# A fused two-layer kernel: the first batch's front of the mix stage moved into the last attention pass

### What is the reference?

```python
x = L0_attn_x
xn = _layernorm(x, axis=-1)
x = x + _L0_attn_ref(xn, Wq, Wk, Wv) + _L0_ffn_ref(xn, gate_w, w1, w2)
xn = _layernorm(x, axis=-1)
x = x + _L1_attn_ref(xn, ...) + _L1_ffn_ref(xn, weight, bias)

# _L1_attn_ref, for each batch
xz = jnp.einsum('bld,ed->ble', hidden_states, in_proj_w)
x, z = jnp.split(xz, 2, axis=-1)
u = jax.nn.silu(conv(x) + conv1d_b)           # causal, 4 taps per channel
x_dbl = jnp.einsum('bld,rd->blr', ut, x_proj_w)   # 16 dt rows, 16 B rows, 16 C rows
delta = jax.nn.softplus(jnp.einsum('blr,dr->bld', dt_low, dt_proj_w) + dt_proj_b)
h = exp(delta * A) * h + delta * B * u        # over the 512 tokens; y = sum over states of h * C
y = y + ut * D_param
return jnp.einsum('bld,ed->ble', y * jax.nn.silu(z), out_proj_w)

# _L1_ffn_ref
xq, xs = _mx_quantize(x2); wq, ws = _mx_quantize(w2)
out = (xq * xs) @ (wq * ws).T + bias
```

### Which lines change?

The first front inside the last attention pass.

The front of batch 0 is issued at fixed steps of the last attention pass: gather, weighing, root, and the rounding to the grid on GpSimd; statistics, block maxima, and the copies of the turned tokens on VectorE; the normalising and the final SiLU on ScalarE; the turn, the x projection and the projection to 48 rows on TensorE. For this batch the x projection is made once, without taps, and VectorE adds the four taps from PSUM, with a new constant `conv_c`. In the mix block the first piece is then preceded by the step projection, the softplus, the z projection, the tap products for the later batches and the rounding of the final weights. Buffers and semaphores that both blocks use are allocated once, by `front_room`: the input projection's taps lie where the experts' `w1` was, `u` where `w2` was, and tokens, rows and normalised values lie in the 32 tiles of `xn_sb`. On GpSimd the gathered rows of batches 0 and 1 are weighed by `tensor_scalar`, which ScalarE did before.

```diff
+FRONT_LOADS = 6
+FRONT_STATS = 28
+FRONT_ACT = {"normalise": 22, "step": 27}
+FRONT_PE = {"turn": 23, "x": (25, 26, 28, 30)}
...
+                    else:
+                        load_front()
                     for g in range(2, GROUPS):
                         place_maxima(b, g)
+
+                def load_front():
+                    for dst, src in ((fr["in_x"][:, :, TAPS - 1, :], io["in_proj_t"].rearrange("(k p) c -> p k c", p=P)[:, :, 0:DI]),
+                                     (fr["conv_c"][:, :, :], io["conv_c"]), (fr["conv_b"][:, :, :], io["conv_b"]), (fr["x_w"][:, :, :], io["x_proj_t"]),
+                                     (fr["rows_w"][2 * NS:, :], io["dt_proj_t"]), (fr["dt_b"][:, :, :], io["dt_b"])):
+                        sp.dma_start(dst, src).then_inc(fr["loaded"], 16)
+                    sp.wait_ge(xn_copied, BATCH)
+                    for f in range(XS):
+                        sp.dma_start(fr["x2"][:, f, :, :], io["x1"][f]).then_inc(fr["x1_loaded"][f], 16)
...
+                def gather(f):
+                    nc.gpsimd.tensor_copy(fr["slot_cur"][:, :], sb["slot"][:, f * TT:(f + 1) * TT])
+                    nc.gpsimd.tensor_copy(fr["gate_cur"][:, :], sb["gate"][:, f * TT:(f + 1) * TT]).then_inc(fr["slot_ready"], 1)
+                    pool.drain()
+                    for t in range(TT):
+                        nc.gpsimd.indirect_dma_start(fr["e_rows"][:, t, :], None, io["expert_out"],
+                                                     bass.IndirectOffsetOnAxis(fr["slot_cur"][:, t:t + 1].bitcast(U32), 0)).then_inc(fr["e_gathered"], 16)
+
+                def front(g):
+                    e_rows, xn, absmax, step = fr["e_rows"], fr["xn"], fr["absmax"], fr["xn_step"]
+                    blocks = lambda t: t.rearrange("p t (n c) -> p (t n) c", c=QB)
+                    n = TT * NBLK
+                    if g == 1:
+                        nc.gpsimd.memset(fr["neg_half"][:, :], -0.5)
+                        nc.gpsimd.memset(fr["eps"][:, :], EPS)
+                        for i, value in enumerate((-1.0, -2.0 ** -22, 1.5 * 2.0 ** 20)):
+                            nc.gpsimd.memset(fr["shifts"][:, i:i + 1], value)
+                        pool.wait_ge(e_stored, EXPERTS * TILES * 16)
+                        gather(0)
+                    if g == 2:
+                        pool.wait_ge(fr["e_gathered"], TT * 16)
+                        for t in range(TT):
+                            nc.gpsimd.tensor_scalar(e_rows[:, t, :], e_rows[:, t, :], fr["gate_cur"][:, t:t + 1], None, ALU.mult)
+                        pool.drain()
+                        pool.wait_ge(fr["x1_loaded"][0], 16)
+                        nc.gpsimd.tensor_tensor(fr["x2"][:, 0, :, :], fr["x2"][:, 0, :, :], e_rows[:, :, :], ALU.add).then_inc(fr["x2_ready"], 1)
+                        rstd, shift, moments = fr["rstd"], fr["shift"], fr["moments"]
+                        pool.wait_ge(fr["moments_ready"], 1)
+                        nc.gpsimd.tensor_tensor(rstd[:, :], moments[:, :, 1], fr["eps"][:, :], ALU.add)
+                        pool.drain()
+                        nc.gpsimd.tensor_tensor(rstd[:, :], rstd[:, :], fr["neg_half"][:, :], ALU.pow)
+                        nc.gpsimd.tensor_scalar(shift[:, :], moments[:, :, 0], -1.0, None, ALU.mult)
+                        pool.drain()
+                        nc.gpsimd.tensor_tensor(shift[:, :], shift[:, :], rstd[:, :], ALU.mult).then_inc(fr["rstd_ready"], 1)
+                    if g == 3:
+                        pool.wait_ge(fr["xt_done"], KD)
+                        pool.wait_ge(fr["scale_ready"], 1)
+                        nc.gpsimd.tensor_tensor(blocks(xn), blocks(xn), fr["inv_scale"][:, :].unsqueeze(2).broadcast_to([P, n, QB]),
+                                                ALU.mult).then_inc(fr["scaled"], 1)
+                        gather(1)
+                        pool.wait_ge(fr["step_scaled"], 1)
+                        for other, op in ((fr["nudge"], ALU.add), (step, ALU.add), (step, ALU.subtract)):
+                            nc.gpsimd.tensor_tensor(xn[:, :, :], xn[:, :, :], other[:, :, :], op)
+                            pool.drain()
+                        nc.gpsimd.tensor_tensor(blocks(xn), blocks(xn), absmax[:, :, 0].unsqueeze(2).broadcast_to([P, n, QB]),
+                                                ALU.mult).then_inc(fr["quant_ready"], 1)
...
+                def front(n):
+                    step = fr["xn_step"]
+                    if n == FRONT_ACT["normalise"]:
+                        act.wait_ge(fr["rstd_ready"], 1)
+                        for t in range(TT):
+                            r = nc.scalar.activation(fr["xn"][:, t, :], fr["x2"][:, 0, t, :], ACT.Identity, scale=fr["rstd"][:, t:t + 1],
+                                                     bias=fr["shift"][:, t:t + 1])
+                        r.then_inc(fr["xn_ready"], 1)
+                    if n == FRONT_ACT["step"]:
+                        act.wait_ge(fr["step_ready"], 1)
+                        nc.scalar.activation(step[:, :, :], step[:, :, :], ACT.Relu, bias=fr["shifts"][:, 0:1])
+                        act.drain()
+                        nc.scalar.activation(fr["nudge"][:, :, :], step[:, :, :], ACT.Identity, scale=-2.0 ** -22, bias=fr["shifts"][:, 1:2])
+                        nc.scalar.activation(step[:, :, :], step[:, :, :], ACT.Identity, scale=1.5 * 2.0 ** 20,
+                                             bias=fr["shifts"][:, 2:3]).then_inc(fr["step_scaled"], 1)
+
+                def front_end():
+                    act.wait_ge(u_conv, DC)
+                    for c in range(0, DC, 2):
+                        r = nc.scalar.activation(fr["u"][:, c:c + 2, :], fr["u"][:, c:c + 2, :], ACT.Silu)
+                    r.then_inc(fr["u_ready"], 1)
+                    act.wait_ge(fr["xp_done"], 1)
+                    nc.scalar.activation(fr["x_rows"][:, :], ps[0:2 * NS + DTR, ST[0], :], ACT.Copy).then_inc(fr["rows_copied"], 1)
...
+                def front_statistics():
+                    dve.wait_ge(fr["x2_ready"], 1)
+                    for t in range(TT):
+                        nc.vector.bn_stats(fr["stats"][:, t, :], fr["x2"][:, 0, t, :])
+                    dve.drain()
+                    for t in range(TT):
+                        r = nc.vector.bn_aggr(fr["moments"][:, t, :], fr["stats"][:, t, :])
+                    r.then_inc(fr["moments_ready"], 1)
+
+                def front_scale():
+                    absmax = fr["absmax"][:, :, 0]
+                    dve.wait_ge(fr["xn_ready"], 1)
+                    nc.vector.tensor_reduce(absmax, fr["xn"].rearrange("p t (n c) -> p (t n) c", c=QB), AX.X, ALU.max, apply_absolute_value=True)
+                    dve.drain()
+                    nc.vector.tensor_scalar(absmax, absmax, 1.0 / GRID_MAX, 1e-30, ALU.mult, ALU.max)
+                    dve.drain()
+                    nc.vector.reciprocal(fr["inv_scale"][:, :], absmax).then_inc(fr["scale_ready"], 1)
+                    for k in range(KD):
+                        dve.wait_ge(fr["xt_done"], k + 1)
+                        nc.vector.tensor_copy(fr["xn_t"][:, k, :], ps[:, S0 + k, :]).then_inc(fr["xt_copied"], 1)
+                    dve.wait_ge(fr["scaled"], 1)
+                    nc.vector.tensor_scalar(fr["xn_step"].bitcast(I32), fr["xn"].bitcast(I32), 0x7F800000, None,
+                                            ALU.bitwise_and).then_inc(fr["step_ready"], 1)
+
+                def convolve(c):
+                    to, taps = fr["u"][:, c, :], fr["conv_c"]
+                    x = ps[:, S0 + c % 2, :]
+                    dve.wait_ge(fr["loaded"], FRONT_LOADS * 16)
+                    dve.wait_ge(u_raw, c + 1)
+                    nc.vector.tensor_scalar(to, x, taps[:, c, TAPS - 1:TAPS], fr["conv_b"][:, c, :], ALU.mult, ALU.add)
+                    for s in range(1, TAPS):
+                        dve.drain()
+                        r = nc.vector.scalar_tensor_tensor(to[:, s:], x[:, 0:SEQ - s], taps[:, c, TAPS - 1 - s:TAPS - s], to[:, s:],
+                                                           ALU.mult, ALU.add)
+                    r.then_inc(u_conv, 1)
...
+                        if n == FRONT_STATS and not more:
+                            front_statistics()
                     finish(1)
 
                     if more:
                         rope(b + 1, 0)
+                    else:
+                        front_scale()
+                        convolve(0)
+                        convolve(1)
                     finish(2)
                     if more:
                         rope(b + 1, 1)
+                    else:
+                        convolve(2)
+                        convolve(3)
                     finish(3)
...
+                def front(n):
+                    if n == FRONT_PE["turn"]:
+                        pe.wait_ge(s_reduced, 2 * ALL * BATCH)
+                        pe.wait_ge(fr["xn_ready"], 1)
```

(169 more changed lines are left out.)

63 lines of the change are left out of this document (18 added, 45 removed).

### What did one profiled run look like?

The page is one execution under the profiler, slowest core; times in us unless marked ns, Lnnn a source line. Parts: engine busy times, 40 slices in busy tenths (PEclk is TensorE's granted clock), DMA queues, the critical chain, the costliest instruction groups (busy, mean ns, idle before and its releaser), DMA issues. The chain is left out here.

```text
span 2075.2 us, 22191 instructions
## 1 busy us (share of the span) xinstructions
PE 1676.9 (81%) x6664; PEld 750.3 (36%) x6664; DVE 1507.7 (73%) x2248; ACT 1019.6 (49%) x1552; POOL 944.7 (46%) x680
## 2 busy tenths in 40 slices
PE   7388999999999999999767759688695959778466
PEld 7252534435262535435223214133241414223122
DVE  6436464654546464655333999999999999999998
ACT  3015334352625334352525675757566575756533
POOL 2710000000000000000156998988889898888863
PEclk9998989898998989898978769688796968778566
DMA  5563543516363533515124232433334233341420
GB/s 188 200 107 103 90 130 59 129 60 96 106 106 103 89 129 62 138 50 95 35 87 163 93 122 86 143 127 118 122 108 162 75 130 112 123 149 55 162 91 11
DMA packets 103188, 223.83 MB, mean 108 GB/s; under 512 B 12769, under 2 KB 65122, under 8 KB 99410
## 3 DMA queue, kind: packets, MB, share of 16 engines
q1 hardware_dynamic: 100050, 214.69, 37.3%
q0 software_dynamic: 3072, 8.37, 1.2%
HBM read 169.56 MB, written 53.48 MB: 107 GB/s over the span
## 5 line engine op out<-in xcount | busy, mean ns | idle before, releaser
L1470 DVE TENSOR_TENSOR_SCAN ps<-ps,work 128x512 f32<-128x512 f32 x512 | 623.5, 1218 | 44.5 <-POOL work L1199 34.8
L1199 POOL TENSOR_TENSOR work<-rep,bc 128x1024 f32<-128x1024 f32 x256 | 600.2, 2365 | 97.5 <-PE ps L1586 80.1
L1345 ACT ACTIVATE ps<-rep,a_neg 128x512 f32<-128x512 f32 x512 | 343.8, 686 | 264.0 <-DVE work L1476 257.2
L710 DVE TENSOR_REDUCE m<-ps 128x1 f32<-128x512 f32 x512 | 328.2, 686 | 166.5 <-PE ps L816 163.5
L633 ACT ACTIVATE prob<-ps 128x1024 f32<-128x1024 f32 x256 | 257.4, 1021 | 226.9 <-PE ps L840 225.0
L1476 DVE TENSOR_TENSOR work<-ps,bc 128x512 f32<-128x512 f32 x512 | 344.3, 673 | 0.0
L1586 PE MATMUL ps<-work,pick 128*32 128x512 f32 x1024 | 181.9, 792 | 167.8 <-DVE work L1476 167.7
L574 POOL TENSOR_TENSOR m_parts<-m,nil 128x16 bf16<-128x16 f32 x32 | 7.0, 220 | 611.0 <-DVE m L710 611.0
L1561 PE MATMUL ps<-xn_t,in_taps 128*128 128x510 f32 (+3 forms) x512 | 238.9, 623 | 10.1 <-ACT xn_t L1269 9.4
L816 PE MATMUL ps<-k_st,q_st 96*128 96x512 bf16 x512 | 202.3, 440 | 34.3 <-DVE m L710 24.9
L840 PE MATMUL ps<-q_st,k_st 99*128 99x512 bf16 x512 | 168.5, 427 | 0.7
(11 more groups left out here) (181 smaller groups left out, 2068.8 us busy)
## 6 DMA issues: line engine op xcount, KB each, us to landing
rep<-rep_rows SPq DMA_DIRECT2D x128, 512.0 KB, 6.4
w<-in_w SPq DMA_DIRECT2D x32, 1024.0 KB
bc<-bc_rows SPq DMA_DIRECT2D x32, 512.0 KB, 4.7
rep_rows<-inputs SPq DMA_DIRECT2D x32, 512.0 KB, 5.4
qk_parts<-parts SPq DMA_DIRECT2D x96, 128.0 KB
q_st<-qk_parts SPq DMA_DIRECT2D x96, 128.0 KB, 9.9
k_st<-qk_parts SPq DMA_DIRECT2D x96, 128.0 KB, 11.0
dispatch<-zeros SPq DMA_DIRECT2D x4, 1280.0 KB, 10.6
```

What stands on the lines that cost most here:

```text
L710: nc.vector.tensor_reduce(m[:, g % 2, qt, 2 * pair + i:2 * pair + i + 1], ps[:, S0 + i, :], AX.X, ALU.max).then_inc(s_reduced, 1)
L1199: nc.gpsimd.tensor_tensor(work[:, n % WS, :, :], rep[:, g % RS, 2 * h:2 * h + 2, 1, :], bc[:, k, 0, :].unsqueeze(1).broadcast_to([P, 2, SE ...
L1345: nc.scalar.activation(state(m), rep[:, g % RS, 2 * h + i, 0, :], ACT.Exp, scale=a_neg[:, c, 2 * h + i, k:k + 1]).then_inc(decay_ready, 1)
L1470: nc.vector.tensor_tensor_scan(state(m), state(m), work[:, n % WS, i, :], 0.0, ALU.mult, ALU.add).then_inc(state_ready, 1)
```

### How fast was the old version?

| | |
|---|---|
| median of three runs | 2071.17 us (2068.81 to 2076.09) |
| the profiled execution's own time | 2077.0 us |
| its span | 2075.2 us |
| granted TensorE clock, mean | 0.854 |
| PE / DVE / ACT / POOL busy | 1676.9 / 1507.7 / 1019.6 / 944.7 us |
| mix block, from its first DMA issue (1032.47) to the end | 1042.7 us |

### What was expected?

Between attention and the mix recurrence, serial hand-overs between engines, not throughput, were taken as the bound. Rows and block change by 1047.5 plus 27.1 put the first scan at 1074.6, 47 us sooner: 2024 us, range 2011 to 2038.

### Faster or slower?

The edit saved 1.8% of the run time.

The changed kernel takes 2035.97 us (median of four runs, 2033.97 to 2038.28) where the kernel before took 2073.63; the ratio is 0.9821, with a 95% interval of 0.9807 to 0.9835. That is 37.7 us less, where 47 were forecast; the time lies at the upper end of the range. The two profiled executions took 2077.0 and 2036.84 us, so the traces differ by 40 us, 2.5 more than the medians. TensorE's busy time falls from 1676.9 to 1658.4 us (48 fewer passes of matmul for the first batch), VectorE's rises from 1507.7 to 1524.0; what is gone on VectorE is idle time.

The account below looks back on a forecast made before the run.

Parts of the forecast that it names:

- The step that the pass grows by 12 to 14 us: Last attention pass, last maximum to last copy of the values: 12 us more than 18.7, plus an estimated 2 for statistics.
- an estimated 2 on top: Last attention pass: statistics between the maxima and GpSimd's root ahead of its split of the maxima add 2 us.
- The step from the pass to the 48 rows: After the last values' copy at 1041.5: a turn, projection (3.63) and copy (0.59) put the projected rows at 1046.5.
- the change of block: From the attention block to the mix block: an estimated 1 us, taking 1046.5 to 1047.5.
- The step that the rest of the front keeps its 27.1 us: Rows' copy to first scan: step projection, softplus, two memory trips and first drive stay 27.1 us; first scan at 1074.6.
- this chain: Mix block's front: tap products and quantising of final weights, now nearer the first scan, may delay it a few microseconds.
- waits of TensorE for the convolution: Moved front of the first batch: TensorE waiting for the convolution may add as much, a few microseconds.
- The step that the recurrence stays as it is: Mix stage behind the first scan: the recurrence is unchanged, its 512 scans taking 623.5 us in all.
- the strongest rival: Recurrence: buffers' new places or moved work stretch the 512 scans by 8%, 50 us, giving 2074 us; slower, chance 0.02.

### Why was the prediction right on the direction and the range, and high on the gain?

**The main cause.** The first batch's front stood alone between two dense stages; it now runs inside the tail of the last attention pass. The stretch from the last maximum of that pass to the first scan fell from 113.0 to 73.2 us, and the time from 2073.6 to 2036.0 us. With the same operations issued behind the pass the kernel took 2067.4 us, so the place is worth about 31 of the 38 us. In that version VectorE again stood 17.0 us and TensorE 24.1 us. Counted the other way, from the kernel that has only the cheaper convolution (2062.4 us), the move with all that goes with it is worth 26; the two counts differ mostly by the mix block's new order, which costs 5.6 us (below).

**The cheap convolution is what lets it fit.** With only the convolution moved to VectorE in the old place the kernel took 2062.4 us, 12 less than before. With four shifted projections in the new place (their weights not multiplied by the taps) it took 2056.0, 20 more than the changed kernel and 18 less than before. Of the 20.5 us of matmuls added there, 19.2 came out at the end of the pass, so the tail is bound by TensorE. Either change alone brings 12 or 18 us, both together 38: VectorE's 12.8 us of taps (four times 0.81 + 2.39) run beside the weights and scores on TensorE. Even the last quarter's (1036.44 to 1040.09) end before ScalarE is free for the SiLU at 1040.9, as ScalarE copies the last values and loads a table first:

```profile
1039.62 1.28 ACT L688 ACT_TABLE_LOAD   x1
...
1040.92 2.00 ACT L688 ACTIVATE front_w<-front_w 128x1024 f32<-128x1024 f32 x2
```

**The step that the pass grows by 12 to 14 us: right.** It was read from the pass before, where a next batch is turned and projected in the tail (30.6 us from the last maximum to the last copy of the values) against 18.7 in the last pass. After the change that stretch is 31.7 us in the last pass, 13.0 more, where 12 and an estimated 2 on top were forecast. The last maximum came no later, as the statistics (1.40 us) fitted in the idle time between the maxima.

**The step from the pass to the 48 rows: right in time, by two errors that cancel.** The last values were forecast to be copied at 1041.5 and were at 1039.6, 1.9 us sooner. From there to the end of the rows' copy the sum had 5.0 us, for a turn, the projection and the copy; it was 7.6, as the sum left out ScalarE's table load and SiLU, 3.3 us in all, of which TensorE stands idle 2.7. The rows were thus in place at 1047.23 instead of 1046.5, and the change of block took 0.3 us instead of the estimated 1. That the two balance was luck.

**The step that the rest of the front keeps its 27.1 us: mis-sized, it takes 33.9.** This term makes up the first scan's lateness, 1081.15 against 1074.6 forecast; the rest of the shortfall in the gain is 2.5 us of spread, as the profiled execution of the kernel before lay 3.4 us above its median and that of the changed kernel 0.9. The overlap with the pass is not the cause: with the same operations behind the pass this part took 33.4 us as well, and with only the convolution changed, so that the mix block kept its old order, 27.8. What is left is the new order of the mix block, in which the constants' loads, the tap products and the rounding of the final weights no longer run beside the front but behind it. It parts in two at the start of GpSimd's first drive, which these rows give for the kernel before and the changed one:

```profile
1119.29 2.34 POOL L1199 TENSOR_TENSOR work<-rep,bc 128x1024 f32<-128x1024 f32 x1
...
1075.09 16.35 POOL L1342 TENSOR_TENSOR work<-rep,bc 128x1024 f32<-128x1024 f32 x7 [0.35 <-DMA rep<-rep_rows]
```

- From the copy to the first drive it is 27.9 us (1047.23 to 1075.09), before 24.6 (1094.67 to 1119.29). The 3.2 us lie in small pieces. The softplus ends 0.5 us later after the copy. Ahead of the first store of the inputs, GpSimd's two operations take 1.78 and 2.08 us instead of 1.26 each, while VectorE makes the tap products, 1.3 us in all. Their store takes 0.4 us longer, and the replicated inputs are 1.0 us slower from their issue to the drive (7.5 against 6.5), with the DMA engines busy at 0.94 between 1070 and 1080.
- From the drive to the first scan it is 6.1 us, before 2.4. Here the wait is new: the decays stand behind the copy of the final weights on ScalarE, that behind the turn on TensorE, and that behind the rounding on VectorE, which ends at 1075.08. In the kernel before, the same rounding ended at 1085.2, while the first scan came at 1121.7, so it was far off the path. With the rounding left out the first scan comes 3.9 us sooner and again waits for the drive.

The rounding ends so late for two reasons. It begins late: the tap products ahead of it wait for the last constant's load until 1057.4 us, and it starts at 1063.10, 16 us behind the copy of the rows. And it takes longer, as GpSimd's rows beside VectorE's in the changed kernel suggest. First VectorE (in order), then GpSimd:

```profile
1064.74 1.75 DVE L1614 TENSOR_TENSOR sz<-sz,front_inv_scale 128x512 f32<-128x512 f32 x1
1066.57 1.33 DVE L1616 TENSOR_SCALAR sz<-sz 128x512 int32<-128x512 int32 x1
...
1068.48 4.92 DVE L1621 SCALAR_TENSOR_TENSOR sz<-sz 128x512 f32<-128x512 f32 x3
...
1062.23 2.08 POOL L1329 TENSOR_TENSOR inputs<-inputs,front_w 128x512 f32<-128x512 f32 x1
...
1068.10 1.42 POOL L1327 TENSOR_TENSOR inputs<-inputs 128x512 f32<-128x512 f32 x1 [0.16 <-issue]
```

The same operations in the kernel before:

```profile
1080.04 0.69 DVE L1499 TENSOR_TENSOR sz<-sz,inv_scale 128x512 f32<-128x512 f32 x1
1080.81 0.43 DVE L1501 TENSOR_SCALAR sz<-sz 128x512 int32<-128x512 int32 x1
...
1081.82 0.69 DVE L1506 SCALAR_TENSOR_TENSOR sz<-sz 128x512 f32<-128x512 f32 x1
```

In the kernel before, where GpSimd was idle from 1079.6 us on, the same three operations took 0.69, 0.43 and 0.69 us, and the whole rounding 7.8 us (1077.34 to 1085.16). Beside GpSimd's scaling of the inputs they take 1.75, 1.33 and 1.59, and the whole 12.0 us (1063.10 to 1075.08). This is 4.2 us more, about the 3.6 us by which the wait between drive and scan grew; VectorE's slowing itself was not taken away in a run of its own, so its share is argued and not shown. GpSimd's was: with the rounding left out, the six scalings behind the first two took 1.26 or 1.27 us each, where in the changed kernel four of the six took 1.42 to 1.53. The Trainium skill, page "SBUF — State Buffer", section "Who interferes with whom", says that a VectorE instruction with two SBUF inputs contends with a GpSimd instruction that reads SBUF. The trace agrees, by the 0.69 and 1.59 us of the same instruction.

The forecast had named this chain as one that may hold the scan back by a few microseconds, but its sum left the term at its old size. It had also named waits of TensorE for the convolution; beside the 2.7 us for the SiLU, the rows of the x projection show none.

**The step that the recurrence stays as it is: right.** From the first scan to the end it is 953.8 us after and 953.5 before, and the 512 scans take 623.6 and 623.5 us. So the strongest rival, scans stretched by 8% through the shared buffers, did not occur.

### What carries over to other kernels?

A stage's first front that runs engine by engine is worth most when it is hidden in the stage before; what it costs there is read from an iteration that already carries such a load. Choose for the hidden work the engine with room, here VectorE for the taps, since the tail passed on 19.2 of 20.5 us added to TensorE. When most of a serial stretch is removed, price again all that used to run beside it: setup work that ended 37 us ahead of the first scan became what ends the wait, because it started late and ran slower beside GpSimd.

### What did the runs show of the hardware?

Operations of VectorE that read one tensor in PSUM and one in SBUF did not get longer beside GpSimd. Two rows of the changed kernel, of the taps for the second and the fourth quarter, and GpSimd's adding beside the fourth:

```profile
1028.06 2.39 DVE L801 SCALAR_TENSOR_TENSOR front_w<-ps,front_conv_c,front_w 128x511 f32<-128x511 f32 x3
...
1037.69 2.40 DVE L801 SCALAR_TENSOR_TENSOR front_w<-ps,front_conv_c,front_w 128x511 f32<-128x511 f32 x3 [0.43 <-issue]
...
1034.78 4.86 POOL L625 TENSOR_TENSOR xn_sb<-xn_sb 128x1024 f32<-128x1024 f32 x2 [0.48 <-issue]
```

In the kernel with only the convolution changed, three taps lie wholly beside such additions:

```profile
1065.37 2.39 DVE L1518 SCALAR_TENSOR_TENSOR u<-ps,conv_c,u 128x511 f32<-128x511 f32 x3
...
1065.16 4.83 POOL L1175 TENSOR_TENSOR xn<-xn,xn_step 128x1024 f32<-128x1024 f32 x2 [0.50 <-issue]
```

With GpSimd computing nothing the three took 2.39 us, and with GpSimd adding two SBUF tensors during most of them 2.40, though a gap of 0.43 us stands ahead of them there; with GpSimd adding all along they took 2.39 again. The same kind of instruction with both tensors in SBUF went from 0.69 to 1.59 us. The same section of the Trainium skill's page "SBUF — State Buffer" says that a VectorE instruction with at most one SBUF input, outside the two-port modes, does not contend with GpSimd; these rows agree. One input in SBUF is not enough by itself: the integer operation of the rounding, with one, took 0.43 us beside an idle GpSimd and 1.33 beside its scaling; no run here shows in which mode it ran. Taps read from PSUM, for their part, kept out of GpSimd's way.
